# Two constant bf16 matmuls beside each TensorE step of the first batch's first four layers

## What was changed

A wrapper around the strand L of TensorE puts `n` = 2 bf16 matmuls (128x128 identity as weights, the identity read four times over as 512 columns) behind each step. They wait for nothing, and write the bank `PO[:, 0, :]`, whose content nobody reads. It is used for the layers f0, at, f1 and l1 of batch 0 alone: 23 steps, 46 matmuls. The strings of `ORDER` and every other step are as before.

```diff
+            def filled(units, n, bank):
+                for _ in units:
+                    for _ in range(n):
+                        mm(bank, identb[:, :], identb[:, :].unsqueeze(1).broadcast_to([128, 4, 128]))
+                    yield
+
             def strand_l():
...
                     if n == "l1":
-                        yield from l1(j, PL, PL, hA[:, PAD:], smL, ln1(j, X[b], PL, rL))
+                        units = l1(j, PL, PL, hA[:, PAD:], smL, ln1(j, X[b], PL, rL))
                     elif n in ("p2", "p3"):
-                        yield from prep(j, int(n == "p3"))
+                        units = prep(j, int(n == "p3"))
                     else:
-                        yield from (att0 if n == "at" else ffn0)(j)
+                        units = (att0 if n == "at" else ffn0)(j)
+                    yield from filled(units, 2, PO[:, 0, :]) if b == 0 and n in ("f0", "at", "f1", "l1") else units
```

## The program it belongs to

```python
x = x + 0.5 * _L0_ffn_ref(_layernorm(x), ...)      # "f0"
x = x + _L0_attn_ref(_layernorm(x), ...)           # "at", a scan over 512 tokens
x = x + 0.5 * _L0_ffn_ref(_layernorm(x), ...)      # "f1"
x = x + 0.5 * _L1_ffn_ref(_layernorm(x), ...)      # "l1", top-1 router with one matrix
x = x + _L1_attn_ref(_layernorm(x), ...)           # state-space layer, two directions
...
# _L0_ffn_ref
r = sigmoid(xr @ W_r.T); k = xk @ W_k.T            # xr, xk: mixes of a token and the one before
out = r * (square(relu(k)) @ W_v.T)
```

## Where the time went without the edit

| | |
|---|---|
| median of 3 executions | 3050.88 us (3049.23 to 3051.01) |
| the profiled execution's own time; its span | 3053.32 us; 3051.5 us |
| TensorE matmul busy | 2483.4 us (81%) |
| VectorE busy | 2444.5 us (80%) |
| ScalarE busy | 1701.9 us (56%) |
| GpSimd busy | 1644.4 us (54%) |
| chain that ended last | VectorE 34%, TensorE 24%, issue 15%, ScalarE 14%, GpSimd 10%, DMA 3% |

### One profiled run, no edit

The page is one execution under the profiler, slowest core; times in us unless marked ns, Lnnn a source line. Parts: engine busy times, 40 slices in busy tenths (PEclk is TensorE's granted clock), DMA queues, the critical chain, the costliest instruction groups (busy, mean ns, idle before and its releaser), DMA issues.

```text
span 3051.5 us, 30205 instructions
## 1 busy us (share of the span) xinstructions
PE 2483.4 (81%) x8456; PEld 873.8 (29%) x8498; DVE 2444.5 (80%) x3541; ACT 1701.9 (56%) x2836; POOL 1644.4 (54%) x1305
## 2 busy tenths in 40 slices
PE   3577675788788977999878878898788888988987
PEld 1122222223233232223332323222232323233222
DVE  2388889899989998989899999999998978256261
ACT  2556544765565737584746658385646463643533
POOL 2167676585844866376737776377646751121102
PEclk7699887889799988798979989998899989999978
DMA  2033232233322323133312323133323321121111
GB/s 89 25 104 98 83 110 85 68 97 103 105 76 66 115 91 104 46 102 95 121 53 93 112 92 112 64 108 106 103 80 95 104 77 39 50 73 57 50 33 42
DMA packets 161048, 253.92 MB, mean 83 GB/s; under 512 B 20336, under 2 KB 58864, under 8 KB 160624
## 3 DMA queue, kind: packets, MB, share of 16 engines
q1 hardware_dynamic: 160880, 251.98, 26.1%
HBM read 233.81 MB, written 16.52 MB: 82 GB/s over the span
## 4 chain that ended last, share of the span: by engine, by line
DVE 34%; PE 24%; issue 15%; ACT 14%; POOL 10%; DMA 3%; another core or an unknown queue 0%; DVEq 0%; SPq 0%; POOLq 0%; ACTq 0%
PE ps L509 24%; DVE nmx L1180 8%; DVE rh L1262 8%; POOL rb L1627 4%; ACT ps L1572 3%; ACT tN L1518 2%; ACT L1309 2%; DVE xif L1248 2%; DVE rh L1268 2%; DMA cr<-shares 2%; POOL tF L1648 2%; DVE xib L1248 2%; POOL rh L1617 2%; POOL tF L1641 1%; DVE tF L1120 1%
## 5 line engine op out<-in xcount | busy, mean ns | idle before, releaser
L1262 DVE TENSOR_TENSOR_SCAN rh<-ps,rb 128x512 f32<-128x512 f32 x512 | 622.7, 1216 | 98.8 <-ACT ps L1572 85.2
L1180 DVE TENSOR_REDUCE nmx<-ps 128x1 f32<-128x512 f32 (+3 forms) x864 | 525.5, 658 | 51.4 <-remote 35.6
L1518 ACT ACTIVATE tN<-ps 128x512 f32<-128x512 f32 (+1 forms) x896 | 461.1, 563 | 145.8 <-PE ps L509 144.5
L1617 POOL TENSOR_TENSOR rh<-rh,cs 128x512 f32<-128x512 f32 x208 | 314.6, 1517 | 346.7 <-DVE rh L1262 345.8
L509 PE MATMUL ps<-tN,strip 128*64 128x512 f32 (+3 forms) x2048 | 483.2, 563 | 3.3 <-issue 2.1
L1627 POOL TENSOR_TENSOR rb<-duf,bs 128x512 f32<-128x512 f32 x256 | 387.1, 1527 | 116.4 <-DVE rh L1262 113.2
L1627 POOL TENSOR_TENSOR rb<-dub,bs 128x512 f32<-128x512 f32 x256 | 384.4, 1519 | 73.0 <-DVE rh L1262 70.3
L509 PE MATMUL ps<-hF,W 128*128 128x512 f32 x592 | 344.8, 666 | 75.6 <-DVE tF L1120 47.3
L509 PE MATMUL ps<-Ks,Qs 128*128 128x512 bf16 (+3 forms) x982 | 304.2, 377 | 49.1 <-DVE nmx L1180 32.8
L509 PE MATMUL ps<-tF,W 128*128 128x512 f32 x544 | 294.5, 634 | 31.2 <-POOL tF L1648 20.9
L1641 POOL TENSOR_TENSOR tF<-tF,cr 128x512 f32<-128x512 f32 x128 | 186.3, 1458 | 232.8 <-DVE tF L1124 147.7
(11 more groups left out here) (240 smaller groups left out, 3795.0 us busy)
## 6 DMA issues: line engine op xcount, KB each, us to landing
cr<-shares SPq DMA_DIRECT2D x256, 256.0 KB, 3.4
bs<-rowsf SPq DMA_DIRECT2D x128, 256.0 KB, 3.6
cs<-rowsf SPq DMA_DIRECT2D x128, 256.0 KB, 3.2
bs<-rowsb SPq DMA_DIRECT2D x128, 256.0 KB, 3.6
cs<-rowsb SPq DMA_DIRECT2D x128, 256.0 KB, 3.3
parts<-spl SPq DMA_DIRECT2D x32, 384.0 KB, 2.7
Qs<-parts SPq DMA_DIRECT2D x384, 32.0 KB
Ks<-parts SPq DMA_DIRECT2D x384, 32.0 KB
```

The costliest lines, as they stand in the source:

```text
L1180: red(nmx[:, 4 * qt + 2 * (i // 4) + a, i % 4:i % 4 + k], o[:, 0:k * nk].rearrange("p (k c) -> p k c", k=k), AX.X, ALU.max, negate=True).t ...
L1262: eng.tensor_tensor_scan(rh[n % NH][:, g, :], PS, rb[n % NBB][:, g, :], 0.0, ALU.mult, ALU.add).then_inc(s_h, 1)
L1518: act(tN[m % NP][:, a, 0:nq], PA[a][:, 0:nq], ACT.Exp).then_inc(s_ex, 1)
L1617: tt(h, h, cs[n % NB][:, :], ALU.mult).then_inc(s_cp, 1)
```

## Forecast, written ahead of the run

Up to about 105 us batch 0's first four layers, one chain, half of it TensorE mostly at the lower clock, set the end; 11 x 0.95 = 10.5 us less 1 us delay gives 9.5 us off, 3041.4 us, range 3031 to 3051.

## Measured

Run time stayed within half a per cent, down by 0.26%.

The changed kernel takes 3039.84 us (median of 9 executions, 3037.42 to 3048.39) against 3049.28 us for the kernel before, measured in turn with it (9 executions, 3040.82 to 3054.06): a ratio of 0.9974, 95% interval 0.9962 to 0.9985. That is 0.26% or 7.9 us by the ratio (4.6 to 11.6); the two medians lie 9.4 us apart. The profiled execution took 3037.42 us, with a span of 3035.6 us.

What follows compares the result with a forecast made beforehand.

Steps and rivals of the forecast that it cites:

- Forecast of 3041.4 us: Batch 0's first four layers: 11 of some 20 low-clock matmuls lifted, 10.5 us, less 1 us of delay: 9.5 us off.
- The clock rises between the two matmuls of a normalization: Between a normalization's two matmuls only about 0.4 of 1.24 us would stay idle, so the clock should rise there.
- It falls again in the long waits: The TensorE waits of 2.32 and 4.22 us stay mostly idle, so the clock falls again in them.
- A few matmuls of the state-space layer are lifted as well: The clock rises ahead of four to six matmuls of f1, some of l1 and a few of the scan layer.
- Delay by the fill, about 1 us: Only pairs, at most 0.75 us each, before the 0.69 us waits may delay a step, by some tenths: about 1 us.
- The later stages only start earlier: Stages behind batch 0's first four layers have their order fixed and should just start earlier; no size of their own.
- The way to the other side: Fill never lifts the clock; pairs delay 23 steps by up to 0.3 us: 7 us more, 3058 us; slower given 0.06.

Runs made afterwards that it cites:

- the graded kernel: The change with fill following the idle time behind each step (0 to 13 matmuls, 110 in all); 0.9946 of the kernel before, median 3031.6 us.

## Review

### Why the prediction was right

The main cause, shown: with two matmuls of fill behind each of the 23 TensorE steps of batch 0's first four layers (f0, `at`, f1 and l1), TensorE's granted clock was at the upper level for all of the stretch from 70 to 90 us, where it had been 0.50 to 0.67; some 15 of the fp32 matmuls of the first four layers became shorter in all or in part, and the state-space layer of batch 0 began at 94.32 us instead of 104.86. The kernel became 9.4 us faster by its medians (3049.28 to 3039.84 us), 7.9 us by the ratio (0.9974, 0.9962 to 0.9985). That it is the clock, and not the presence of instructions, is shown by a kernel with the same 46 matmuls of 8 columns each, which ended this stretch 0.8 us later than the kernel before and ran at 1.0016 of its time. The Trainium skill, "TensorE: Matmul & The Clock Gate", section "Part 1: The HAM clock gate", says that activity releases the throttle. The traces agree: one and the same fp32 matmul took 2.07 us or 1.13 us by what stood before it.

Point by point, with the prediction's step first:

- Forecast of 3041.4 us, 9.5 us off, as 11 matmuls of 0.95 us less 1 us of delay. The time was 3039.84 us. By the timeline f0 gained 1.7 us, f1 4.4, l1 4.3 and `at` 0.1, together 10.5: matmuls shorter by 11.9 us in all, as much as 12.5 of them at 0.95, less 1.4 us of delay. The sum was right and its terms nearly so; their places were in part luck, since f0's 1.7 us were not in the forecast and the matmuls of the state-space layer that were in it did not come in this trace. That the time came out within 1.6 us of the forecast is luck as well: its interval spans 7 us, and the same two kernels measured once more gave a ratio of 0.9961, 11.9 us.
- The clock rises between the two matmuls of a normalization, where 0.4 us stay idle. It did so in f1: 0.32 us stayed idle and the second matmul took 1.12 us instead of 2.07. How sharp this is was not foreseen: with one matmul of fill behind each step 0.75 us stayed idle there, the matmul took 2.07 us, and the whole kernel gained nothing (0.9999, 0.9982 to 1.0015).
- It falls again in the long waits. It did so in `at`, the second layer: its last matmul took 2.07 us, as before. With a fill measured by each wait (up to 13 matmuls, 110 in all) the clock stayed up through `at`, the stretch ended 19.7 us earlier than in the kernel before instead of 10.8, and the ratio was 0.9946 (0.9929 to 0.9963).
- A few matmuls of the state-space layer are lifted as well. In the first trace they weren't: its first ones took 3.75 us for four records, as before. In a second trace of the same kernel they took 1.95 us, and the layer's way to its normalized input 4.7 us instead of 6.5 (6.7 in the kernel before). So this step holds in some executions.
- Delay by the fill, about 1 us, before the waits of 0.69 us, with a pair of at most 0.75 us. The size was nearly right, the place was wrong, and the 0.75 came from a mean of mostly faster matmuls. At the lower clock a pair took 0.85 us off a wait (2.52 to 1.67 us); at the upper one it fits into 0.69 us and leaves 0.25. What it did delay were two steps of `at`, matmuls of 32*32, that don't wait for each other. Before, their four records stood in one stretch of 1.91 us, as long as one of the two takes alone at the lower clock; with fill between them they followed each other, and from the start of the first to the start of the matmul behind them 7.22 us passed, where the kernel before took 6.13. That already the shortest fill in this place costs the overlap is shown with 8 columns instead of 512: 7.42 us. These 1.1 us took back nearly all of the 1.2 us by which the layer's first three matmuls were shorter (1.38, 1.85 and 1.81 us against 2.05, 2.07 and 2.08). With nothing between the two, and the clock up, the same way took 5.53 us.
- The later stages only start earlier. The end of batch 0's state-space layer moved by 10.7 us and the first store by 11.0. A pure delay of the first matmul by 19.4 us, by added VectorE work in the set-up, moved the time by 19.5 (12 to 27). In the eight other runs that moved the end of this stretch by 10 us or more, all of them to an earlier time, the time moved by 0.5 to 0.9 of that; whether the rest is lost or is spread of the measurement stays open.
- The way to the other side, fill that never lifts the clock and delays steps by 7 us, did not occur in any run: with one matmul of fill behind each step the clock hardly rose, but the stretch did not get longer either (it ended 0.9 us earlier).

### What to carry to other kernels

Where the chain passes through TensorE with waits of 1 to 4 us and nothing else to run, as in the head of a software pipeline, constant matmuls into a free bank can be worth their place, but the amount has to follow the waits: none between two steps that don't wait for each other (it cost 1.1 us here, and 1.3 us even with 8 columns), enough in the long waits (up to 13 gave 19.7 us of the stretch instead of 10.8), and half of the change's fill gave nothing. Judge it by where the chain stands at the end of the head, which one trace shows within some 4 us, while single executions of one kernel lie 13 to 23 us apart. And look at the set-up first: moving GpSimd's clearing of tiles behind VectorE's constants started the first matmul 12.6 us earlier, more than the change gave in the whole head; 7.2 us of it reached the head's end, because GpSimd's own first step then had to wait for the clearing.

### What was not expected of the hardware

- VectorE's scalings and casts of 128x128 took 2.9 to 3.6 us by their records (two overlap at a time) while GpSimd cleared tiles, and 0.2 to 0.3 us without it; they ended within 0.1 us of a memset's end. Multiplies of two fp32 tensors of 128x512 kept their 0.6 to 0.7 us beside the same memsets, with one input in PSUM as with both in SBUF (in the kernel with 14 added ones, the first at 15.10 us took 0.67 us and the next three 1.88 together, while a memset ran from 15.06 to 18.60). The Trainium skill, "GPSIMD Engine Reference", section "1. Specifications", names contention over the SBUF interfaces for VectorE instructions in a 2-port mode or with two SBUF inputs; the traces show contention for the scalings and casts (whether these ran in such a mode they do not show), but none for the multiplies with two SBUF inputs beside memsets, which read nothing; there the measurement decides. The contention explains too why 14 added multiplies, 8.4 us of VectorE, delayed the first matmul by 4.9 us only: the multiplies themselves were not held, behind them the memsets were over, and the four casts took 0.2 us each.
- Before its first change the record of the clock can't be trusted: in the kernel before it says 1.00 from the start to 38 us, while the matmuls at 19.32 and 23.88 us took 2.05 and 2.08 us, as long as at a recorded 0.50. The length of a known matmul tells the level.
- Two matmuls of 32*32 with no instruction between them took 1.91 us together at the lower clock and, in the graded kernel, 1.08 at the upper, hardly more than one alone (1.91 and 1.04); even matmuls of 8 columns between them ended that.
- The same program reached the state-space layer's normalized input at 100.8 us in one trace and at 96.9 in another, because the clock rose at different matmuls: the second one took 2.08 us in the first trace and 1.13 in the other, and the first four records of that layer 3.75 us and 1.95.
